# Graph attention on one core: three tiles' sums in one PSUM bank, alternating banks from step to step, and rows of x and output in halves of four heads

### What does this kernel compute?

```python
h = jnp.maximum(_layernorm(x, axis=-1), 0.0)
# one layer of graph attention on h
h = jnp.einsum('ni,hif->hnf', x, W)
s1 = jnp.einsum('hnf,hf->hn', h, a1)
s2 = jnp.einsum('hnf,hf->hn', h, a2)
scores = leaky_relu(s1[:, :, None] + s2[:, None, :], negative_slope=0.2)
scores = jnp.where(adj[None] > 0, scores, NEG_BIG)
att = softmax(scores, axis=-1)
out = jnp.einsum('hnm,hmf->hnf', att, h)
out = transpose(out, (1, 0, 2)).reshape(N, 512)
return x + elu(out)          # x is the layer's untransformed input
```

### What was edited?

The eight tiles of a step are put into three groups, of 3, 3 and 2 tiles. A group has one bank for its b sums and another for its c sums, 130 columns a tile. Group 0 has two such pairs of banks (banks 0 to 3) and alternates between them from step to step, so its start value no longer waits for the step just ended; groups 1 and 2 have banks 4 to 7. `take_sums` has six operations (of 390, 390 and 260 columns, each for c and for b) instead of eight of 260, and stands now behind `make_b` of k = 2 instead of behind `make_c` of k = 0. `empty_rows` has three matmuls of up to 390 columns instead of eight of 130. `LAST` is 1 instead of 2. The rows of x and of the output are held in two halves of four heads each (1 MB, rows of 1 KB): a half is stored in four transfers of 256 KB, one beside each of the chunks 2 to 5 of the step after the next head has begun, and the next half loaded likewise one step later, instead of four stores of 512 KB in a row at the start of a block and four loads of 512 KB in a row.

```diff
-        res, at4 = carve(scratch, 0, (BT, D), f32, 4)
+        res, at4 = carve(scratch, 0, (2, BT, D // 2), f32, 4)
...
-        LAST = 2
+        LAST = 1
...
-        TP = BT // 2
+        SUMS_AT = 2
+        GROUPS = ((0, 3), (3, 3), (6, 2))
+        NG = len(GROUPS)
+        group_of = [g for g, (_, count) in enumerate(GROUPS) for _ in range(count)]
+        turn_sums = psum[:, 0:4 * 512].rearrange("p (a w r) -> p a w r", a=2, w=2)
+
+        def group_sums(g, which, parity):
+
+            count = GROUPS[g][1]
+            if g == 0:
+                return turn_sums[:, bass.ds(parity, 1), which, 0:count * HALF].rearrange("p a r -> p (a r)")
+            return bank[2 * g + 2 + which][:, 0:count * HALF]
...
             def take_sums(n):
                 last = n - 1
 
-                def scale_c(i):
-
-                    if i < TP - 1:
-                        dve.wait_ge(banks_done, (BT - 1) * last + 2 * i + 2)
+                def scale_c(g):
+                    first, count = GROUPS[g]
+                    if g < NG - 1:
+                        dve.wait_ge(banks_done, (NG - 1) * last + g + 1)
                     else:
                         dve.wait_ge(pair_done, PD0 + NU * n)
...
+                def add_b(g):
+                    first, count = GROUPS[g]
+                    dve.wait_ge(scaled, NG * last + g + 1)
+                    sums = c_sums[:, first:first + count, :].rearrange("p t r -> p (t r)")
+                    nc.vector.tensor_tensor(sums, sums, group_sums(g, 0, last & 1), ALU.add).then_inc(acc_read, 1)
 
                 scale_c(0)
-                for i in range(1, TP):
-                    scale_c(i)
-                    add_b(i - 1)
-                add_b(TP - 1)
+                for g in range(1, NG):
+                    scale_c(g)
+                    add_b(g - 1)
+                add_b(NG - 1)
...
             def add_residual(n):
                 last = n - 1
                 dve.wait_ge(elu_steps, 2 * n)
-                dve.wait_ge(res_loaded, 16 * (BT // 2) * (block_of(last) + 1))
-                cols = res[:, :, bass.ds((last & (H - 1)) * F, F)]
+                for k in range(2):
+                    dve.wait_ge(res_loaded[k], 16 * (BT // 2) * rows_needed(last, k))
+                cols = res[:, bass.ds(half_of(last) & 1, 1), :, bass.ds((last & (H // 2 - 1)) * F, F)].rearrange(
+                    "p a t f -> p (a t) f")
...
-            FINISH = {0: take_sums, 4: add_halves, 6: invert, 8: normalise, 16: elu_below, 18: elu, 22: add_residual}
+            FINISH = {4: add_halves, 6: invert, 8: normalise, 16: elu_below, 18: elu, 22: add_residual}
...
                 for k in range(0, NU, 2):
                     make_b(s, k)
+                    if before and k == SUMS_AT:
+                        take_sums(s)
                     make_b(s, k + 1)
...
-            def empty_rows(s, t):
-
-                if t % 2 == 0:
-                    pe.wait_ge(acc_read, TP * s + t // 2 + 1)
+            def empty_rows(s, g):
+
+                free = NG * (s - 1) + g + 1 if g > 0 else NG * (s - 2) + 1
+                if free > 0:
+                    pe.wait_ge(acc_read, free)
+                count = GROUPS[g][1]
                 nc.tensor.matmul(
-                    bank[t][:, HALF:2 * HALF].rearrange("p (l f) -> p l f", l=2), tiny[:],
-                    fill_parts[:, s & (H - 1), None, :].broadcast_to([P, 2, FE]), start=True, stop=False,
+                    group_sums(g, 1, s & 1).rearrange("p (t f) -> p t f", f=FE), tiny[:],
+                    fill_parts[:, s & (H - 1), None, :].broadcast_to([P, 2 * count, FE]), start=True, stop=False,
                     skip_group_check=True)
...
                 for t in range(BT):
-                    empty_rows(s, t)
+                    if t == GROUPS[group_of[t]][0]:
+                        empty_rows(s, group_of[t])
...
+            def load_rows(half, us):
+                if half >= 2 and us[0] == 0:
+                    pool.wait_ge(res_stored[half & 1], 16 * (BT // 2) * (half // 2))
+                for u in us:
+                    pool.dma_start(res[:, half & 1, 2 * u:2 * u + 2, :], rows_of(xb_tiles, half, u)).then_inc(
+                        res_loaded[half & 1], 16)
+
+            def store_rows(half, us):
+                pool.wait_ge(res_done, H // 2 * (half + 1))
+                for u in us:
+                    pool.dma_start(rows_of(out_tiles, half, u), res[:, half & 1, 2 * u:2 * u + 2, :]).then_inc(
+                        res_stored[half & 1], 16)
...
             for s in range(NS):
+                half, at = s // (H // 2), s % (H // 2)
                 for c in range(NAC):
                     if s < MASKED:
                         load_adjacency(s, c)
-                    if c == 2 and s % H == 1 and s > H:
-                        load_rows(s // H)
-                if s % H == 0 and s > 0:
-                    store_rows(s // H - 1)
-            store_rows(NB - 1)
+                    if half > 0 and at == 1 and c >= 2:
+                        store_rows(half - 1, [c - 2])
+                    if half > 0 and at == 2 and c >= 2 and half + 1 < 2 * NB:
+                        load_rows(half + 1, [c - 2])
+            store_rows(2 * NB - 1, range(BT // 2))
```

More of the change, by code:

```diff
@@ L182, in halved, with half_of, rows_needed @@
             return within(tile >> 1, count)
+        def half_of(step):
+            if isinstance(step, int):
+                return step >> (H.bit_length() - 2)
+            return within(step >> (H.bit_length() - 2), 2 * NB)
+        def rows_needed(step, slot):
+            if isinstance(step, int):
+                return (step // (H // 2) + 2 - slot) // 2
+            return within((step + (2 - slot) * (H // 2)) >> (H.bit_length() - 1), NB + 1)
         def block_of(step):
@@ L722, in gat_kernel @@
         fill_ready = sem("fill_ready")
-        res_loaded = sem("res_loaded")
+        res_loaded = [sem(f"res_loaded{k}") for k in range(2)]
         res_done = sem("res_done")
-        res_stored = sem("res_stored")
+        res_stored = [sem(f"res_stored{k}") for k in range(2)]
         block = ctx.enter_context(nc.Block())
@@ L799, in _ @@
             nc.vector.sem_inc(mask_ready, NAC)
-            nc.vector.sem_inc(acc_read, TP)
             nc.vector.sem_inc(tile_moved, 16)
@@ L830, in make_c @@
                     in1=adjacent(s, k, 2), op0=ALU.bitwise_xor, op1=ALU.bitwise_and).then_inc(c_ready, 1)
-            def halves(i, which):
-                return psum[:, 2 * i * 512:(2 * i + 2) * 512].rearrange("p (t r) -> p t r", r=512)[
-                    :, :, which * HALF:(which + 1) * HALF]
             def take_sums(n):
                 last = n - 1
-                def scale_c(i):
-                    if i < TP - 1:
-                        dve.wait_ge(banks_done, (BT - 1) * last + 2 * i + 2)
+                def scale_c(g):
+                    first, count = GROUPS[g]
+                    if g < NG - 1:
+                        dve.wait_ge(banks_done, (NG - 1) * last + g + 1)
                     else:
@@ L846, in scale_c @@
                     nc.vector.tensor_tensor(
[L847 to L854, removed]
+                        c_sums[:, first:first + count, :], group_sums(g, 1, last & 1).rearrange(
+                            "p (t r) -> p t r", t=count),
+                        coef[:, bass.ds(last & (H - 1), 1), bass.ds(BT * block_of(last) + first, count)].rearrange(
+                            "p a t -> p (a t)")[:, :, None].broadcast_to([P, count, HALF]), ALU.mult).then_inc(scaled, 1)
+                def add_b(g):
[3 more added lines that the diff above has]
+                    nc.vector.tensor_tensor(sums, sums, group_sums(g, 0, last & 1), ALU.add).then_inc(acc_read, 1)
                 scale_c(0)
-                for i in range(1, TP):
-                    scale_c(i)
-                    add_b(i - 1)
-                add_b(TP - 1)
+                for g in range(1, NG):
+                    scale_c(g)
+                    add_b(g - 1)
+                add_b(NG - 1)
             def add_halves(n):
-                dve.wait_ge(acc_read, TP * (n + 1))
+                dve.wait_ge(acc_read, NG * n)
                 nc.vector.tensor_tensor(wsum, c_sums[:, :, 0:FE], c_sums[:, :, FE:HALF], ALU.add).then_inc(
@@ L940, in _ @@
                 step(s, False, MOVED, True)
+            take_sums(NS)
             for finish in FINISH.values():
@@ L955, in wait_for, with products @@
                     pe.wait_ge(c_ready, C0 + CS * s + k // 2 + 1)
-            def products(k, e, t, stop):
+            def products(s, k, e, t):
+                first, count = GROUPS[group_of[t]]
                 for which, of in enumerate((b8, c8)):
                     last = nc.tensor.matmul(
-                        bank[t][:, which * HALF:(which + 1) * HALF], of[:, k % RING, t * P:(t + 1) * P, e],
-                        parts_ring[k // CH % SLOTS][:, k % CH, e, which, 0:HALF], start=False,
```

(48 more changed lines are left out.)

### What does the profiler show before the change?

One profiled execution on the slowest core, in us unless ns is written; L12 is line 12 of the kernel. 1 busy time (PEld: TensorE's weight loads), 2 busy tenths in 40 slices (PEclk: granted clock), 3 DMA queues, 4 the chain that ended last, 5 costly groups with the idle time before them and its releaser, 6 DMA issues.

```text
span 2616.6 us, 94232 instructions
## 1 busy us (share of the span) xinstructions
PE 2380.7 (91%) x38226; PEld 2262.4 (86%) x38226; DVE 2304.6 (88%) x3383; ACT 2228.2 (85%) x2221; POOL 211.4 (8%) x345
## 2 busy tenths in 40 slices
PE   7999106999999999998999999999989999999997
PEld 3555006999998999998999999999989999999997
DVE  4434897999998999998999999999989999999987
ACT  3333348999999999999999998999989999999995
POOL 1222001000001000001000001000010000000000
PEclk9999557999999999999999999999999999999998
DMA  5555568666668656669565677666586664333222
GB/s 165 182 180 176 167 238 245 164 183 174 180 181 211 189 165 179 167 179 238 163 192 158 190 177 210 182 172 190 158 215 175 179 183 131 116 122 95 87 87 68
DMA packets 389930, 445.66 MB, mean 170 GB/s; under 512 B 164720, under 2 KB 337136, under 8 KB 389616
## 3 DMA queue, kind: packets, MB, share of 16 engines
q1 hardware_dynamic: 349008, 292.78, 41.4%
q0 software_dynamic: 40608, 147.87, 17.1%
HBM read 363.33 MB, written 39.52 MB: 154 GB/s over the span
## 4 chain that ended last, share of the span: by engine, by line
PE 64%; DVE 10%; issue 6%; DMA 3%; ACT 3%; DVEq 1%; SPq 1%; ACTq 0%; POOL 0%
PE psum L959 64%; ACT arena L775 3%; DVE arena L827 2%; DMA scratch<-parts_dram 2%; DVE arena L806 1%; DVE scratch L638 1%; DVE scratch L853 1%; DVE arena L821 1%; DVE scratch L644 1%; DVE scratch L846 1%; SPq L195 1%; DVE adj_bytes L644 0%; DMA adj_bytes<-in_adj 0%; DMA arena<-s1t_dram 0%; DVEq L806 0%
## 5 line engine op out<-in xcount | busy, mean ns | idle before, releaser
L775 ACT ACTIVATE arena<-arena,neg_s 128x1024 int8 (+1 forms) x1968 | 2053.3, 1138 | 26.9 <-DVE arena L827 14.0
L959 PE MATMUL psum<-arena 128*128 128x130 f16 x24576 | 1441.8, 220 | 37.7 <-DVE arena L827 27.0
L959 PEld LDWEIGHTS psum<-arena 128*128 128x128 fp8e5 x24576 | 1416.8, 98 | 45.7 <-issue 45.5
L821 DVE SCALAR_TENSOR_TENSOR arena<-arena,pattern 128x512 int32<-128x512 int32 x1152 | 823.7, 744 | 105.5 <-PE psum L959 99.6
L959 PE MATMUL psum<-scratch,arena 128*128 128x130 f16 x12288 | 721.9, 221 | 11.7 <-DMA scratch<-parts_dram 11.7
L959 PEld LDWEIGHTS psum<-scratch,arena 128*128 128x128 fp8e5 x12288 | 706.8, 98 | 15.5 <-DMA scratch<-parts_dram 12.2
L827 DVE SCALAR_TENSOR_TENSOR arena<-arena 128x1024 int32<-128x1024 int32 x576 | 701.0, 1217 | 0.0
L806 DVE TENSOR_SCALAR arena<-arena,neg_s 128x1024 uint8 (+1 forms) x336 | 251.7, 749 | 0.0
L1011 POOL DMA_DIRECT2D adj_bytes<-in_adj x234 | 123.6, 528 | 1578.3 <-DVE mask L191 1567.2
L191 DVE TENSOR_SCALAR mask<-adj_bytes 128x1024 uint8<-128x1024 int32 x285 | 194.8, 689 | 20.9 <-DMA adj_bytes<-in_adj 11.5
L969 PE MATMUL psum<-em,tiny 128*128 128x130 bf16 x384 | 85.5, 223 | 136.6 <-DVE arena L827 136.6
(11 more groups left out here) (81 smaller groups left out, 644.5 us busy)
## 6 DMA issues: line engine op xcount, KB each, us to landing
adj_bytes<-in_adj POOLq DMA_DIRECT2D x234, 512.0 KB, 4.5
arena<-parts_dram SPq DMA_DIRECT2D x192, 544.0 KB, 3.9
scratch<-parts_dram SPq DMA_DIRECT2D x96, 544.0 KB, 4.9
adj_bytes<-in_adj SPq DMA_DIRECT2D x51, 512.0 KB, 4.4
arena<-s1t_dram SPq DMA_DIRECT2D x48, 512.0 KB, 5.2
parts_dram<-scratch SPq DMA_DIRECT2D x16, 1088.0 KB, 4.6
scratch<-in_x SPq DMA_DIRECT2D x24, 512.0 KB, 5.5
scratch<-in_x POOLq DMA_DIRECT2D x24, 512.0 KB, 6.9
```

The costliest lines, as they stand in the source:

```text
L775: nc.scalar.activation(cmps[:, k % CRING, :, e], s1b[:, bass.ds(s & 1, 1), :].rearrange("p a n -> p (a n)"), ACT.Sign, bias=neg_s2[:, 2 * ...
L821: nc.vector.scalar_tensor_tensor(out=b32[:, k % RING, :], in0=cmp32[:, k % CRING, :], scalar=pattern32[:, bass.ds(k * H + (s & (H - 1)), 1 ...
L959: last = nc.tensor.matmul(bank[t][:, which * HALF:(which + 1) * HALF], of[:, k % RING, t * P:(t + 1) * P, e], parts_ring[k // CH % SLOTS][ ...
```

### What were the times without the change?

| what | value |
| --- | --- |
| time, median of three runs | 2615.71 us |
| time of the profiled execution, and its span | 2618.5 us, 2616.6 us |
| busy over the span: PE, DVE, ACT, POOL | 2380.7, 2304.6, 2228.2, 211.4 us |
| busy from 1400 to 1900 us: PE, DVE, ACT | 488.75, 479.93, 477.80 us of 500 |
| PE idle from 440 to 2600 us before its products: released by `make_c` on DVE | 27.0 us, 48 times |
| the same, released by a load of parts | 11.7 us, 3 times |
| the same, "issue" (no releaser shown) | 10.7 us, 4 times |
| granted TensorE clock from 440 to 2610 us | 0.99 to 1.00 |
| last products end, last store is issued, span ends | 2599, 2604.91, 2616.6 us |

### What was predicted before the run?

The prediction took TensorE to bound the second part, so only its idle time and a little at the tail could be given back. 14 + 24 + 3 = 41 us; 2615.7 - 41 = 2575 us, between 2560 and 2602.

### What happened to the run time?

The edit saved 1.1% of the run time.

The changed kernel takes 2588.25 us (median; 2587.23 to 2592.93, four runs). Its ratio to the kernel before is 0.9887, with a 95% interval of 0.9861 to 0.9913: faster by 0.9 to 1.4%. Over four runs, one more than were on hand at first, the kernel before has a median of 2616.93 us. The medians are 28.7 us apart, the spans of the two traced executions 31.4 us.

A forecast was written before the change was run, and what follows sets the result against it.

The forecast's parts named there:

- The term of the bursts: Steps behind a block's burst of stores: four at 7.6 us extra, 30 us; 256 KB transfers beside adjacency chunks save 24 us.
- The term of the turn: TensorE's stop for make_c of k = 2 in every step: shorter sums save 0.3 us in 47 turns, 14 us.
- The slower kernel that the prediction feared: Group 1's sums and c of k = 2 late, 1 us idle in 47 turns, bursts merely move: about 2655 us; slower 0.04.
- The term of the end: Tail of the kernel: the last store, 11.7 us for 2 MB, takes 3 us less with 1 MB.

### Why the prediction held in sum, and missed in its first term

The forecast was 2575 us, within 2560 to 2602, as a sum of three terms: 14 us saved at the turns of steps, 24 us at the bursts of row transfers, 3 us at the end. The measured time is 2588.25 us, ratio 0.9887 (0.9861 to 0.9913). That it lies in the range is in part luck: of the 41 us forecast 28.7 came, and they are made of one term that turned its sign, one that was half as large again as forecast, and a cost of 6.6 us in the first step that the sum did not have.

**The main cause.** The gain comes from the rows of x and of the output alone. With only the rows changed the kernel took 2583.51 us (ratio 0.9869, 0.9840 to 0.9897), with only the banks and sums changed 2613.9 us (ratio 0.9996, 0.9979 to 1.0012). Before, the step behind the start of a block had 2 MB of stores issued in a row 3.9 us ahead of it and 2 MB of loads in a row 21 to 23 us behind its beginning. In the one looked at closely, the DMA share was 0.91 for 0.60 in the step ahead, loads of parts landed up to 20.7 us after their issue, VectorE waited 4.5 us for its adjacency chunk, and TensorE stopped for 3.54 and 2.28 us, and both stops began before the loads were issued. Four such steps took 53.39, 52.85, 52.35 and 56.99 us; after the change they take 44.90 us each, 36.0 us less together.

**The term of the bursts: mechanism right but for the clock, size too small.** The prediction counted four of them at 7.6 us, 30 us in all, and 24 saved. One disturbed step had been measured and multiplied by four, and it was the shortest of them; they cost 36.6 us above 44.74, and the change takes back nearly all. The prediction began with the premise that only TensorE's idle time can be given back. About 26 of the 36.6 us were idle time; for the other 10 TensorE was busy, with the same products, while its granted clock was at the lower level behind the stops (0.94 to 0.97 over such a step, 0.50 from 1573 to 1575 us, 1.00 in an undisturbed step). After the change it is 1.00 in those steps. With the transfers of a half issued in a row again, the kernel took 2596.48 us, and in its trace about 5 us of the 36 came back.

**A cost that the prediction did not have.** The first step of the second part went from 46.35 to 52.92 us. Eight transfers of 256 KB stand at its start where four of 512 KB stood; the mask's transpose took 20.23 us for 14.00, and the parts behind it on the same queue came 4.1 us too late for TensorE. Behind that stop the granted clock was 0.50 (432.7 to 437 us), and over the step it was 0.91 for 0.95 before: 4.7 of the 6.6 us are idle time, 1.9 are products at the lower clock. With the second half loaded one step later the first step was 46.73 us.

**The term of the turn failed.** The change makes three tiles' sums one operation. The prediction had the sums 0.3 us shorter, left a remainder of 0.2 us for the late start of group 1, and booked 0.3 us in each of 47 turns, 14 us. The step became 0.10 us longer, 44.84 for 44.74, together with a few steps slowed by the row transfers 4.3 us in 43 steps. The durations of the operations were right: 0.55 us at 390 columns for the 0.557 estimated, and 2.56 us for the six instead of 2.80 for the eight. What failed is the assumption, unsaid in the prediction, that they start as soon as `make_b` is through. Groups of VectorE's queue instructions (DVEq) for the first operation of the sums, first before and then after, columns: number, ns min/median/max, first and last start:

```profile
L846 DVEq FUSED_REGOPS  x4: 129/132/214, 1503.7 to 1506.3; - x4
...
L846 DVEq ALU_OP  x1: 45/45/45, 1503.6 to 1503.6; - x1
```

```profile
L862 DVEq FUSED_REGOPS  x4: 76/135/214, 1495.2 to 1496.5; - x4
...
L862 DVEq ALU_OP  x2: 40/42/45, 1495.2 to 1495.3; - x2
```

These are gone where the loops are written out and semaphore counts and addresses are constants. Before the change, the first of them ran at 1503.6, over 1 us ahead of the operation that starts at 1504.69, beneath `make_c`. After it, the group's sums come with the last k alone (`LAST` = 1), the first register instruction carries the wait for them, and it runs at 1495.2. Three more of its line stand between it and the operation at 1495.68, while `make_b` leaves VectorE free at about 1495.37. These 0.3 us outweigh the 0.24 us that the shorter sums saved: from the start of the operation behind `make_c` of k = 0 to the start of `make_c` of k = 2 it was 4.79 us and is 4.86 us. They also bring a second stop for TensorE, ahead of group 1's start value.

The Trainium skill, "Perfetto Trace Analysis", section "Sequencer-only Instruction (DRAIN, etc)", says that an instruction which the sequencer handles alone waits there for its semaphore, and the next one is fetched only after it. By that rule the address work cannot run ahead of the wait, and the trace agrees: nothing of the sums' line runs before 1495.2.

With VectorE's loops written out, so that counts and addresses are constants, the changed kernel took 2575.97 us, its step 44.46 us, and the second stop was gone. The same edit of the kernel before gave 44.50 us. So of the loss, 0.14 us a step is additional register work in the path, and the new arrangement alone would save 0.04 us a step, about 2 us in all: even without registers, the turn would not have given the 14 us forecast. The reason is that the sums, started on time, do not keep their 0.24 us. With the loops written out they take 2.71 us (1491.12 to 1493.83) for 2.77 in the kernel before (1497.19 to 1499.96), as the second of the six begins only when group 1's last product has ended, by an estimate from TensorE's lines; a stop of 0.16 us stays ahead of the products of k = 2. Which of the four register instructions costs the 0.14 us, the one with the wait or those that the alternating banks brought, was not separated.

**The slower kernel that the prediction feared** is the mechanism that came true: sums that start later, with computed bank addresses, and late for group 1 and for `make_c` of k = 2. It was priced at 1 us more idle time in each of 47 turns, and came at 0.10 us a step, beside bursts that vanished and did not merely move. Its 2655 us are also 8 us below their own terms: 47 us on 2615.7 give 2663.

**The term of the end.** 3 us were forecast for a last store of 1 MB instead of 2; from the last product's start to the end it is 13.9 us for 17.7, 3.8 us less.

### What carries over to other kernels?

When the profile shows a kernel at its limit in nearly every step, list the lengths of all steps, not of one: four of 48 held 36 us here. Read the granted clock of each such step too: the mean over 500 us showed 0.99 to 1.00 where the four steps had 0.94 to 0.97. Here bulk transfers that nobody waits for did less harm in small pieces between those that somebody waits for, and eight of them ahead of the first step cost it 6.6 us. An operation moved to just behind a late wait brings its address arithmetic into the path: look at the queue's register instructions ahead of it, and at where the wait stands among them. And when stops are compared, count them too: products follow one another every 0.0575 us and the record of one lasts 0.22 us, so by an estimate each stop costs 0.16 us more than the idle time that is shown.

### What was not expected of the hardware?

Register instructions of VectorE's queue take 40 to 223 ns each in these traces. Without them, with the loops written out, a step of 44.74 us of the kernel before got 0.24 us shorter, though TensorE is 98% busy in it. They stood behind waits that were released late: the idle time ahead of `make_b` of k = 1, behind the wait for its ring slot, went from 0.34 to 0.21 us in the kernel before and from 0.35 to 0.21 us in the changed one.

GpSimd's queue took 2.78 us to issue the last four stores of 256 KB with rows of 1 KB, and 2.11 us for four of 512 KB with rows of 2 KB (timelines of the ends, the changed kernel and then the one before):

```profile
2578.00 2.78 POOL L1056 DMA_DIRECT2D out<-scratch  x4 [141.16 <-DVE scratch L913]
```

```profile
2604.91 2.11 POOL L1023 DMA_DIRECT2D out<-scratch  x4 [310.66 <-DVE scratch L893]
```

Half the bytes took longer to issue: 0.70 us a transfer for 0.53.
